# Recasting the kernel generation at the front of a state-space plus low-rank-FFN layer, with the shifted kernel matrix written by one SBUF-to-SBUF DMA

**Profiler page.** The page is one execution under the profiler, slowest core; times in us unless marked ns, Lnnn a source line. Parts: engine busy times, 40 slices in busy tenths (PEclk is TensorE's granted clock), DMA queues, the critical chain, the costliest instruction groups (busy, mean ns, idle before and its releaser), DMA issues.

```text
span 1890.5 us, 25734 instructions; the slowest of 8 cores (1875.2 to 1890.5 us)
## 1 busy us (share of the span) xinstructions
PE 1797.7 (95%) x8734; PEld 812.3 (43%) x8734; DVE 1101.4 (58%) x1430; ACT 434.3 (23%) x647; POOL 156.6 (8%) x300
## 2 busy tenths in 40 slices
PE   7799999999989999999989999999998999999983
PEld 5334444444434444444423444444443444444442
DVE  7464444443376556666645767767638666666653
ACT  5142222221101111111234222222111111111122
POOL 2000000000010110000200000000010000000000
PEclk9899999999999999999999999999999999999995
DMA  9755666666687787776876788888776665666669
GB/s 149 118 174 91 104 102 103 105 106 106 114 185 133 140 151 144 132 130 127 149 136 170 144 179 190 186 184 186 160 154 167 124 125 123 129 133 134 107 203 303
DMA packets 107783, 274.26 MB, mean 145 GB/s; under 512 B 10230, under 2 KB 46584, under 8 KB 107646
## 3 DMA queue, kind: packets, MB, share of 16 engines
q0 software_dynamic: 42512, 155.30, 52.4%
q1 hardware_dynamic: 65144, 117.33, 19.2%
HBM read 347.13 MB, written 76.81 MB: 224 GB/s over the span
## 4 chain that ended last, share of the span: by engine, by line
PE 78%; DMA 12%; DVE 6%; issue 3%; ACT 0%; DVEq 0%; SPq 0%; POOL 0%; ACTq 0%; POOLq 0%
PE ps L632 76%; DMA OUT<-S 3%; DMA G<-u 2%; DMA OUT<-W 2%; DMA G<-TS 1%; DVE G L1238 1%; DVE S L1206 1%; DVE G L1034 1%; DMA W<-U 1%; DMA TS<-S 1%; DMA G<-Kpad 1%; DMA W<-V 0%; DVE W L1178 0%; DVE W L1174 0%; DVE S L1208 0%
## 5 line engine op out<-in xcount | busy, mean ns | idle before, releaser
L632 PE MATMUL ps<-G,W 128*128 128x512 bf16 x7168 | 1560.7, 380 | 22.6 <-DVE W L1196 7.8
L632 PEld LDWEIGHTS ps<-G,W 128*128 128x128 bf16 x7168 | 699.1, 98 | 874.8 <-issue 43.6
L1174 DVE TENSOR_TENSOR W<-W 128x2048 bf16<-128x2048 bf16 x64 | 78.3, 1223 | 193.3 <-DMA W<-V 97.6
L290 POOL DMA_DIRECT2D W<-V x128 | 67.7, 535 | 888.2 <-PE ps L632 805.5
L1612 ACT ACTIVATE S<-S 128x1024 f32<-128x1024 bf16 x56 | 59.3, 1058 | 326.2 <-DVE S L1438 248.6
L1196 DVE TENSOR_TENSOR W<-W 128x2048 bf16<-128x2048 bf16 x64 | 78.2, 1221 | 91.3 <-DMA W<-U 54.5
L290 POOL DMA_DIRECT2D W<-U x128 | 67.6, 528 | 740.0 <-PE ps L632 691.8
L1647 ACT ACTIVATE S<-G 128x512 f32<-128x512 bf16 x128 | 80.3, 627 | 152.4 <-DVE S L1218 151.9
L1218 DVE TENSOR_TENSOR S<-S 128x512 f32<-128x512 f32 x124 | 84.9, 685 | 31.4 <-ACT S L1647 31.4
L1206 DVE TENSOR_TENSOR S<-zin,S 128x512 f32<-128x512 bf16 x64 | 43.9, 687 | 81.7 <-DMA OUT<-S 81.7
L1184 DVE TENSOR_TENSOR W<-W 128x2048 bf16<-128x2048 bf16 x64 | 78.4, 1225 | 7.3 <-DVE W L1178 0.9
(11 more groups left out here) (303 smaller groups left out, 1051.8 us busy)
## 6 DMA issues: line engine op xcount, KB each, us to landing
W<-V POOLq DMA_DIRECT2D x128, 512.0 KB, 7.4
W<-U POOLq DMA_DIRECT2D x128, 512.0 KB, 7.5
G<-u POOLq DMA_DIRECT2D x32, 512.0 KB, 26.1
YD<-G SPq DMA_DIRECT2D x64, 256.0 KB, 3.7
S<-YD SPq DMA_DIRECT2D x32, 512.0 KB, 8.5
OUT<-S SPq DMA_DIRECT2D x64, 256.0 KB, 7.0
OUT<-W SPq DMA_DIRECT2D x32, 512.0 KB, 11.2
ZD<-S SPq DMA_DIRECT2D x28, 512.0 KB, 5.8
```

The source lines that it names most:

```text
L290: g.dma_start(out=W[:, o:o + 2048], in_=src[r, :, x:x + 2048]).then_inc(sA[name][n % 2], 16)
L632: return t.matmul(o, w, x, start=start, stop=stop, skip_group_check=True)
L1174: v.tensor_tensor(wt_(n, "S3"), wt_(n, "A11"), wt_(n, "S1"), OP.subtract).then_inc(dW["S3"], 1)
```

**Timings so far.**

| what | value |
|---|---|
| median of 3 runs (range) | 1892.3 us (1887.13 to 1965.49) |
| profiled execution's own time | 1892.38 us |
| its span on the slowest core | 1890.5 us (cores: 1875.2 to 1890.5) |
| TensorE matmul busy | 1797.7 us, 95% of the span |
| TensorE weight loads busy | 812.3 us, 43% |
| VectorE busy | 1101.4 us, 58% |
| ScalarE busy | 434.3 us, 23% |
| chain that ended last | PE 78%, DMA 12%, DVE 6%, issue 3% |
| mean granted TensorE clock, slowest core | 0.978 |
| DMA moved | 274.26 MB, mean 145 GB/s |

**Task.**

```python
x = layernorm(x + s4(x, Lambda, p, q, Vc, Ct, Bp, D, log_step))   # along the last axis, 4096 long
x = layernorm(x + x @ W_eff.T + bias)

# s4: K = ifft(c * (k00 - k01 / (1 + k11) * k10)).real            # the kernel, 4096 taps
#     y = causal_convolution(u, K) + D * u
# W_eff = U_top*relu(S_top*alpha+beta) @ Vh_top + U_tail*S_tail @ Vh_tail
#         + (U_tail_r*S_tail_r) * relu(D) @ R @ Vh_tail_r
```

**Change tried.**

- `Hk` is written by one DMA from SBUF to SBUF: source and padding are one row, `zrow` directly ahead of `krow` in the same partition, and its 128 overlapping stretches go to 128 partitions. `Kpad`'s two stores and their waits are gone.
- `bw` and the first four weight loads behind it wait for that DMA.
- The constants come in four loads instead of three, in another order; `ON` and `I2` are gone from them (`onesd` and `neg` are set by memset at the start). The loads of `u` still wait for the second one, which is now 272 columns instead of 904.
- `weights` runs once over all four quarters instead of over three and then one; it now waits for `k11`. The `ee` matmuls stand together behind chunk 3, and ScalarE makes both state copies of chunks 0 to 2.
- `q_rows(2)`, `q_rows(3)` and their copies move behind the solve, to chunks 11 and 12; the `G0` matmul moves behind `state_ins(13)`.
- The first matmuls of `st` 0, `h` 1 (`evens`) move ahead of the wait for `dMr`. The weight sums of step 0 (`sum_3`, `sum_1`, `sum_2`, `sum_4`) move from ahead of the mean's copy to behind `st` 3 to 6; `sum_4` of the second pass moves in the same way.

```diff
-          ("kR", 8), ("I", 128), ("kD", 8), ("I2", 128), ("ON", 128), ("SW", 128), ("VcT", 128),
+          ("kR", 8), ("I", 128), ("kD", 8), ("SW", 128), ("VcT", 128),
           ("QL", 128), ("QS", 128),
           ("J", 128), ("F1", 128), ("F2", 128), ("E8", 8), ("wt", 512)]
-CST_A, CST_B = CST["kR"][0], CST["J"][0]
+CST_A, CST_B, CST_C = CST["kR"][0], CST["VcT"][0], CST["J"][0]
...
     kv = scratch(128)
+    zrow = scratch(128)
     krow = scratch(128)
-    zrow = scratch(128)
...
+        g.wait_ge(sHk, 16)
         g.dma_start(out=bw[:, :], in_=IN["bw"][:, :]).then_inc(sBw, 16)
         for name in ("A21", "A22", "A11", "A12"):
             load_w(0, name)
...
         s.dma_start(out=cst[:, CST_A:CST_B], in_=IN["cst"][:, CST_A:CST_B]).then_inc(sCsB, 16)
+        s.dma_start(out=cst[:, CST_B:CST_C], in_=IN["cst"][:, CST_B:CST_C]).then_inc(sCsC, 16)
         s.dma_start(out=uq, in_=IN["uq"][:, :]).then_inc(sUq, 16)
-        s.dma_start(out=cst[:, CST_B:NCST], in_=IN["cst"][:, CST_B:NCST]).then_inc(sCsC, 16)
+        s.wait_ge(sUq, 16)
+        s.wait_ge(sCsC, 16)
+        s.dma_start(out=cst[:, CST_C:NCST], in_=IN["cst"][:, CST_C:NCST]).then_inc(sCsD, 16)
         s.dma_start(out=Sel[:, :], in_=IN["Sel"][:, :]).then_inc(sSel, 16)
+        s.wait_ge(kAC, AC_K["krow"])
         s.wait_ge(kDV, DV_K["zrow"])
-        s.dma_start(out=bass.AP(Kpad, 0, [[128, 1], [1, 128]]), in_=zrow[0:1, :]).then_inc(sKz, 16)
-        s.wait_ge(kAC, AC_K["krow"])
-        s.dma_start(out=bass.AP(Kpad, 128, [[128, 1], [1, 128]]), in_=krow[0:1, :]).then_inc(sKr, 16)
-        s.wait_ge(sKz, 16)
-        s.wait_ge(sKr, 16)
-        s.dma_start(out=Hk, in_=bass.AP(Kpad, 1, [[1, 128], [1, 128]])).then_inc(sHk, 16)
+        s.dma_start(out=Hk, in_=bass.AP(krow.tensor, krow.offset - 127, [[krow.ap[0][0], 1], [1, 128], [1, 128]])
+                    ).then_inc(sHk, 16)
...
         state_steps(1)
         state_ins(2)
-        t.wait_ge(kDV, DV_K["wt3A"])
-        for q in range(3):
-            ee_part(q)
-        t.wait_ge(kAC, AC_K["k11"])
-        q_rows(2)
         state_steps(2)
         state_ins(3)
         state_steps(3)
-        t.wait_ge(kDV, DV_K["wt3B"])
+        t.wait_ge(kDV, DV_K["wt3"])
+        t.wait_ge(kAC, AC_K["k11"])
+        for q in range(3):
+            ee_part(q)
         ee_part(3).then_inc(kPE, 1)
-        q_rows(3)
         state_ins(4)
...
+        t.wait_ge(kAC, AC_K["krow"])
         t.matmul(bank(4)[:, 0:128], HC, O[:, 0:128], start=True, stop=True).then_inc(kPE, 1)
         state_ins(11)
         state_steps(11)
+        q_rows(2)
+        state_ins(12)
+        q_rows(3)
+        state_steps(12)
+        state_ins(13)
         t.wait_ge(sHk, 16)
+        t.wait_ge(kDV, DV_K["o8"])
         t.matmul(bank(5)[:, 0:128], C("J"), Hk, start=True, stop=True).then_inc(kPE, 1)
-        state_ins(12)
-        state_steps(12)
...
                     if st == 0 and h == 0:
                         t.wait_ge(dM, p + 1)
+                        t.wait_ge(sSel, 16)
                         mm(bank(6), Sel[:, :], msb, True, True).then_inc(pMs, 1)
+                        h, c = 1, 8
+                        evens()
+                        h, c = 0, 0
                         t.wait_ge(dMr, p + 1)
...
-        weights(0, 3, "A")
-        z_copy_v(v, 0)
-        z_copy_v(v, 1)
-        q_split(2)
-        weights(3, 4, "B")
-        z_copy_v(v, 2)
+        weights(0, 4)
         z_copy_v(v, 3)
...
-                sums_123(0)
-            sum_4(32 * p)
             v.wait_ge(pM, p + 1)
             v.tensor_copy(msb, bank(7)).then_inc(dM, 1)
...
+                if p == 0 and st == 3:
+                    sum_3(0)
+                if p == 0 and st == 4:
+                    sum_1(0)
+                if p == 0 and st == 5:
+                    sum_2(0)
+                if st == 6:
+                    sum_4(32 * p)
...
     def z_copy(s, c):
         s.wait_ge(pZ, 2 * c + 1)
         s.copy(zc(0, c + 1, 0), bank((c % 2) * 2)).then_inc(aZ, 1)
+        if c < 3:
+            s.wait_ge(pZ, 2 * c + 2)
+            s.copy(zc(0, c + 1, 1), bank((c % 2) * 2 + 1)).then_inc(aZ, 1)
```

More of the change, by code:

```diff
@@ L48 @@
     *[f"{x}{b}" for b in range(4) for x in ("R", "DR")],
-    "D1", "sc0", "sct", "sc1", "ones", "masks", "neg",
-    *[f"{x}{b}" for b in ("A", "B") for x in (
+    "D1", "sc0", "sct", "sc1", "masks",
+    *[x for x in (
         "kv", "kw", "br", "ww1", "ww2", "ws", "wsi", "a1", "a2", "x", "b1", "b2", "y", "ty", "X", "tx", "Y",
@@ L217, in sem @@
         return es.enter_context(nc.semaphore(name))
-    sCsA, sCsB, sCsC, sTan, sUq, sKz, sKr, sHk, sSel, sBw = [sem(n) for n in (
-        "sCsA", "sCsB", "sCsC", "sTan", "sUq", "sKz", "sKr", "sHk", "sSel", "sBw")]
+    sCsA, sCsB, sCsC, sCsD, sTan, sUq, sKz, sKr, sHk, sSel, sBw = [sem(n) for n in (
+        "sCsA", "sCsB", "sCsC", "sCsD", "sTan", "sUq", "sKz", "sKr", "sHk", "sSel", "sBw")]
     kPE, kDV, kAC = sem("kPE"), sem("kDV"), sem("kAC")
@@ L468, in k_group @@
         o = bank(4 + e % 4)
-        RI, DI = cst[:, CST["kR"][0]:CST["kR"][0] + 136], cst[:, CST["kD"][0]:CST["kD"][0] + 136]
+        at_ = CST["kR"][0]
+        RI, DI = cst[:, at_:at_ + 136], cst[:, at_ + 8:at_ + 144]
         if e < 4:
@@ L492, in state_step @@
     def state_step(t, c, tb):
-        t.wait_ge(dZ if tb else aZ, c)
+        if c <= 3:
+            t.wait_ge(aZ, 2 * c - 1 + tb)
+        elif tb == 0:
+            t.wait_ge(aZ, c + 3)
+        else:
+            t.wait_ge(dZ, c - 3)
         t.matmul(bank((c % 2) * 2 + tb), MTb[:, :], zc(0, c, tb), start=False, stop=True,
@@ L509, in ee_part @@
             for j in range(4):
-                rhs = RDv[:, q, j:j + 4:3, 8:136] if j < 3 else RDv[:, q, 6:8, 8:136]
+                at_ = (8 * q + (j if j < 3 else 6)) * 136 + 8
+                n_ = 400 if j < 3 else 128
+                rhs = RDx[:, at_:at_ + 2 * n_].rearrange("p (x s) -> p x s", x=2)[:, :, 0:128]
                 m = t.matmul(bank(4)[32 * j:32 * j + 32, 0:256].rearrange("p (x s) -> p x s", x=2),
@@ L518, in o_step @@
             t.wait_ge(kDV, DV_K[f"o{i}"])
-            t.matmul(bank(6 + (i + 1) % 2)[:, 0:k], Pst[i], O[:, 0:k], start=True, stop=True
+            t.matmul(bank(5)[:, 0:k], Pst[i], O[:, 0:k], start=True, stop=True
                      ).then_inc(kPE, 1)
@@ L526, in tensor_kernel_gen @@
         t.wait_ge(sCsA, 16)
-        t.wait_ge(sCsB, 16)
+        t.wait_ge(sCsC, 16)
         t.matmul(bank(1)[:, 500:501], C("VcT")[0:64, :], C("Bp")[0:64, :], start=True, stop=True
@@ L530, in tensor_kernel_gen @@
         t.wait_ge(kDV, DV_K["epid"])
-        t.matmul(bank(0)[:, 504:506], C("ON")[0:64, :], col[0:64, 60:62], start=True, stop=True
+        t.matmul(bank(0)[:, 504:506], onesd[0:64, :], col[0:64, 60:62], start=True, stop=True
                  ).then_inc(kPE, 1)
@@ L562, in tensor_kernel_gen @@
         t.wait_ge(kAC, AC_K["HT"])
-        t.wait_ge(sCsC, 16)
+        t.wait_ge(sCsD, 16)
         t.matmul(bank(0)[:, 0:128], C("J"), HT[:, 128:256], start=True, stop=True)
@@ L608, in tensor_kernel_gen @@
         t.wait_ge(kDV, DV_K["er"])
-        t.matmul(bank(5)[0:1, 384:512], col[:, 80:81], H[:, 0:128], start=True, stop=True).then_inc(kPE, 1)
-        t.matmul(bank(6)[:, 0:1], Pst[0], col[:, 80:81], start=True, stop=True).then_inc(kPE, 1)
+        t.matmul(bank(4)[0:1, 384:512], col[:, 80:81], H[:, 0:128], start=True, stop=True).then_inc(kPE, 1)
+        t.matmul(bank(5)[:, 0:1], Pst[0], col[:, 80:81], start=True, stop=True).then_inc(kPE, 1)
         for i in range(8):
@@ L619, in tensor_kernel_gen @@
         state_steps(11)
+        q_rows(2)
[3 more added lines that the diff above has]
+        state_ins(13)
         t.wait_ge(sHk, 16)
+        t.wait_ge(kDV, DV_K["o8"])
         t.matmul(bank(5)[:, 0:128], C("J"), Hk, start=True, stop=True).then_inc(kPE, 1)
-        state_ins(12)
-        state_steps(12)
     def tensor_program(t):
         tensor_kernel_gen(t)
-        t.wait_ge(sBw, 16)
-        t.wait_ge(sSel, 16)
         M = bank(7)
@@ L667, in tensor_program @@
                 for c in range(13, 16):
-                    if c < 15:
+                    if c == 14:
                         for tb in range(2):
                             state_in(t, c, tb)
-                    else:
+                    elif c == 15:
                         for tb in range(2):
@@ L675, in tensor_program @@
                         t.wait_ge(kDV, DV_K["g1w"])
+                        t.wait_ge(dQ, 4)
                     for k in range(4):
@@ L684, in tensor_program @@
                     mean_u(k, False)
-                t.wait_ge(aZ, 15)
-                t.wait_ge(dZ, 15)
+                t.wait_ge(aZ, 18)
+                t.wait_ge(dZ, 12)
                 for g in range(2):
@@ L707, in tensor_program @@
                 if c:
-                    t.wait_ge(aZ, 15 + c)
+                    t.wait_ge(aZ, 18 + c)
                     if c < 15:
```

(57 more changed lines are left out.)

**Effect.** New time over old: 0.9869, so faster.

| | before | changed |
|---|---|---|
| median of the runs | 1892.3 us | 1864.72 us (1863.35 to 1867.21, 4 runs) |
| ratio to before | | 0.9869, interval 0.9838 to 0.99 |
| profiled execution's own time, its span | 1892.38 us, 1890.5 us | 1863.55 us, 1861.8 us |
| spans of the cores | 1875.2 to 1890.5 us | 1850.6 to 1861.8 us |
| first block product's first snapshot sum (VectorE), median core | 157.3 us | 137.0 us |

What follows compares the result with a forecast made beforehand. TensorE was taken to bound the kernel, with a gapped latency chain in its first 97 us. Terms 4 + 1 + 5.9 + 2.5 + 3.5 + 1 + 1 - 1.5 = 17.4 us off 1892.3 gave 1875 us, range 1866 to 1885.

Steps and rivals of the forecast that it cites:

- The solve: Before a state step, TensorE's 4.5 us wait mostly goes, about 4 us; Q-row matmuls moved behind the solve give 1 us.
- The start counted 1 us more: At the kernel's beginning, the smaller constant load may start everything 1 us earlier.
- The clock: From 77 to 83 us, TensorE's clock of 0.59 should not fall once the gap is gone: 2.5 us gained.
- The transfer: One transfer of some 10 us, started earlier, lands while chunks 7 to 13 run; TensorE's 5.9 us idle goes.
- the wait for the mean weights: Between G0 and the mean weights, a new wait appears as nothing hides VectorE's chain: 1.5 us lost.
- The held weight loads: Weight loads delayed by the change are needed only long after; no cost or gain in the sum.
- The mean's path: TensorE's waits for the mean, 1.9 and 1.7 us, shrink: 3.5 us gained in the first pass.
- The 1 us counted for the second pass: At the second pass's waits for the mean, the same shrinking gains 1 us.
- The slower side: In the products, about 1% less clock, or delayed weight loads push the first back: 1897 us; slower by over 2%: 3%.

**Why the prediction was wrong.**

The direction and most mechanisms were right; the size was too small. 1875 us was given, with 1866 to 1885; 1864.72 us was measured. The forecast gain was 17.4 us, the measured one 24.8 (19 to 31 by the interval). **The step that failed is the price of the waits in the sum: they were counted almost as they stood, with 2.5 us for one slow stretch of TensorE's clock behind them. The reduced clock cost TensorE 7.5 us ahead of the first product in the kernel before and 1.7 in the changed one, so 5.8 us came back.** Two further steps missed. The weight sums ahead of the mean's copy were counted by the waits they showed, but in the changed kernel they would have cost 8.6 us. And holding back the weight loads was put at nothing, where it was worth 7.1 us in one kernel.

**The main cause of the gain** is that one latency chain ahead of the first block product was cut at several places at once. VectorE's first snapshot sum of that product (below, the first product) begins on the median core at 137.0 instead of 157.3 us, 20.3 us earlier. Putting the parts back one on top of the other gives the account: with the solve's old order (weights on VectorE in two runs, Q-row matmuls ahead of the solve) the first product came 6.5 us later, with the store and load through DRAM as well 0.9 more, and without the hold (`bw` and the first four weight loads wait until `Hk` has landed) 7.1 more, to 151.5 us. The remaining 5.8 us to the kernel before are left for the old path of the mean, the old constants and small edits, which were not put back on top of these.

**What of the 20.3 us the sum had.** The terms that act ahead of the first product came to 16.4 us. The waits and their new one were counted as 5.9 + 4 + 3.5 - 1.5 = 11.9 us. On the slowest cores 5.9, 4.5, 1.9 and 0.9 us of waiting are gone and 2.1 new, 11.1 us: the waits themselves were sized well. With 5.8 us of clock and 1.4 for the start the rows give 18.3 us; the last 2 us are not traced.

**The solve, counted as 4 us for the weights' wait and 1 us for the Q rows: too small.** The start counted 1 us more, so the matmul that makes the tap row (the first 128 taps, `krow`) was to come some 6 us earlier, beside what a wait for its transfer would yield. It came 13.0 us earlier on the median core (61.4 to 48.4). TensorE's wait of 4.5 us was gone, 3.1 us of Q-row matmuls no longer stood ahead of the solve, and the start gave 1.6 us at the tap row, measured by putting the constants back. The missing term is the clock, 3.4 us. The 2.0 us read for the later pair of Q-row matmuls hold some of it already: in the changed kernel, at full clock, the pair takes 1.12 us.

**The clock, counted as 2.5 us at one place: it was lost at three.** The stretch from 77 to 83 us, clock 0.59, was counted. Left out were the one behind the wait for the state copy, 0.57 of full clock from 50.5 to 58.5 us, 3.4 us lost, and the one behind the waits for the mean, 0.50 and 0.76 from 96 to 100 us, 1.5 us lost. Over the first 100 us of the slowest core the granted clock was 0.91 before and 0.98 in the changed kernel. These are mixtures of the two levels, 1.2 and 2.4 GHz. The Trainium skill ("TensorE: Matmul & The Clock Gate", "Part 1: The HAM clock gate (the "warmup" mystery)") has the reduced clock as the default, which activity lifts. The rows of this case agree in kind. Between 38 and 100 us, on all cores of the two kernels and the seven variants, the waits of 2.7 to 6.9 us had a clock of 0.50 to 0.76 over the 7 us behind them, and the waits of 0.8 to 1.1 us had 1.00. Waits of about 2 us went both ways: behind the 2.1 us in the changed kernel it was 0.76 on seven cores and 1.00 on one.

**The transfer, counted as 5.9 us for a single one started earlier: right as a gain, wrong as a cause.** It landed at 57.2 us, before TensorE asked for it (the `G0` matmul) at 62.4. But with the store and load through DRAM in its place the changed kernel was only 0.2 us later at the first product (about 1.0 between cores with the same clock behind the wait for the mean weights), while the same single transfer alone in the kernel before brought 7.5 us. Earlier tap row, single transfer and held weight loads each remove the same wait; any one of them does most of it.

**The held weight loads, counted as costless because "needed only long after": incomplete.** They were worth 7.1 us in the kernel with the old solve and DRAM transfers: without the hold the small load of 64 KB took 10.2 us to land, with it 2.8. The loads issued by GpSimd were in flight on the same 16 DMA engines, though the small one was issued by SyncE. The Trainium skill ("DMA: Bandwidth & Descriptors", "Queues, rings and completion order") says each DMA engine takes turns between its queues, a packet at a time; the two times to landing agree with that in kind. And "long after" is true only because the weight sums were moved as well: in their old place VectorE asked for the weights 3.2 us before they landed at 75 us.

**The mean's path, counted as 3.5 us from its two waits: too small for the changed kernel.** Put back, it costs 8.6 us. With TensorE 18 us earlier at this point, VectorE's sums of the first weights would have met weights that land at 75 us; it waited 3.2 us for them, TensorE waited 5.4 us for VectorE, and ran at clock 0.50 from 80 to 90 us behind that. So the move of the sums is what lets the rest of the gain through. The wait for the mean weights, counted as 1.5 us against it, was 2.1. The 1 us counted for the second pass came to about 0.5: its first product starts 20.8 us earlier, against 20.3 in the first pass.

**The slower side, that TensorE would be granted less clock later or the first product be pushed back,** did not occur: the 7168 product matmuls were busy 1560.1 us after 1560.7.

**What stays open.** Of 24.8 us, 20.3 are there at the first product and 20.3 at the second pass's mean rows. The other 4.5 appear at the end; 2.9 of them in the last output stage, which took the median core 38 instead of 41 us. It took 41 us as well in the changed kernel with only the constants put back, and 38 with only the DRAM transfers put back. That last kernel, with its first product at 137.2 us, was 21 us below the kernel before by its ratio (0.9888). So the last 4 us may be chance; no run separated them. With the ratio 1892.3 us becomes 1867.5, inside the range that was given, so that the time fell 1.3 us below it and not just inside is within the noise; that the clock's term was too small is not, since on all eight cores the granted clock of the first 100 us rose from 0.90 or 0.91 to 0.98 or more. The column has a gap: it reads 1.00 for TensorE's start as well, where the same pair of 128x128 matmuls took 0.64 instead of 0.39 us until 28 us (until 26 in the changed kernel), so it misses a slow stretch that both kernels have. Which of the edits of the solve's part brings its 7 us, the single run of the weights, ScalarE's copies or the place of the Q rows, was not separated, nor why a wait of about 2 us costs clock on one core and not on another.

**What to carry to other kernels.**

In this kernel a small transfer on the critical path paid for the bulk loads in flight on the same DMA engines, though another engine had issued them; holding back loads that are not needed soon can be worth as much as making the transfer shorter. Parts that remove the same wait do not add: a part's worth is to be stated with the kernel in which it was measured (7.5 us here, 0.2 us there). When a chain is moved earlier, look for the next thing that it will meet (here weights that land at 75 us). Price each long wait of TensorE with the slow stretch behind it, here 3.4 us for a wait of 4.5 and 2.6 us for one of 5.9. Differences of 1 to 2 us are to be compared between cores with the same clock.

**What the runs showed of the hardware.**

A DMA from one SBUF partition to 128, in 128 stretches of 512 bytes that overlap by all but 4, took 7.8 to 8.9 us beside bulk loads, over the cores of four kernels, and 4.0 to 4.1 us when it was issued at 59 us, as the last of `u` ran out. The same 64 KB read from DRAM took 9.5 to 10.8 us beside bulk loads in two kernels, 7.6 to 9.1 in a third, and 2.6 to 3.2 us with the DMA engines nearly idle (busy share 0.02 to 0.23 from 61 to 65 us). So reading all from one partition was no obstacle here: issued at 48 to 55 us beside the loads of `u`, the two forms took about the same time. No run compares them on idle engines. A store of 512 bytes took 1.1 to 1.3 us on nearly idle engines and 4.5 to 5.5 us under load, about four times as long.
